# Input products of an LSTM in three bfloat16 parts, and i's first product moved behind g's

### What is the reference?

```python
xW = jnp.einsum('ntd,dg->ntg', x, Wx) + b          # x (2, 1024, 256), Wx (256, 1024)
c0 = jnp.zeros_like(h0)                            # h0 = cond_1024 (2, 256)
def step(carry, xw_t):
    prev_h, prev_c = carry
    a = xw_t + prev_h @ Wh                         # Wh (256, 1024)
    i = jax.nn.sigmoid(a[:, :Hdim])
    f = jax.nn.sigmoid(a[:, Hdim:2 * Hdim])
    o = jax.nn.sigmoid(a[:, 2 * Hdim:3 * Hdim])
    g = jnp.tanh(a[:, 3 * Hdim:])
    next_c = f * prev_c + i * g
    next_h = o * jnp.tanh(next_c)
    return ((next_h, next_c), next_h)
_, hs = jax.lax.scan(step, (h0, c0), jnp.swapaxes(xW, 0, 1))
return x + jnp.swapaxes(hs, 0, 1)
```

### Which lines change?

The input products read three exact bfloat16 parts of x and of Wx (the upper halves of the float32 words, the upper halves of the first remainder, and the second remainder). A block is now 32 steps; each of its 8 chunks takes 18 bfloat16 products of 64 columns, six in each of three steps, so that 24 of 32 steps hold six. VectorE cuts x once in a block and Wx once ahead of and in the first steps. In a step, i's first product with the new h no longer stands ahead of f's last four, but behind g's. f's and g's sums have two columns (before: three), and each of the two takes three addition products (before: two). The sums are cut by two VectorE operations a half group (before: four), h's low part uses tanh_o as it is, without VectorE's 1 + tanh_o, and the first step has its own float16 products and sums instead of float32 products. Sigmoids are halved in the tanhs' scale, not in the weights.

```diff
...
+SPREAD = 3
 LAG = 2
...
-            def put_beside(ps, g, u, start):
-
-                x = xw_sb[:, :, u // HALF, g, u % HALF]
-                pe.matmul(ps[:, :, 1:3], ident[:], x[:, :, 0:2], start=start, stop=False, skip_group_check=True)
-                return pe.matmul(ps[:, :, 2], ident[:], x[:, :, 2], start=False, stop=not start, skip_group_check=True)
-
-            def put_one(ps, g, u, start):
-                for part in range(X_PARTS):
-                    mm = pe.matmul(ps, ident[:], xw_sb[:, :, u // HALF, g:g + 1, u % HALF, part], start=(start and part == 0),
-                                   stop=(not start and part == X_PARTS - 1), skip_group_check=True)
+            def put(ps, g, r, u, start):
+
+                q = u // HALF
+                for part, sums in enumerate((upper(xw_whole[:, r, q]), upper(xw_left[:, q]), xw_rest[:, q])):
+                    x = sums.rearrange("p (m g) (u b) -> p m g u b", m=M, b=B)[:, :, g, u % HALF]
+                    mm = pe.matmul(ps, ident[:], x, start=(start and part == 0), stop=(not start and part == PARTS - 1),
+                                   skip_group_check=True)
                 return mm
...
+            def block_products(out, chunk, piece, first, last):
+
+                m, g = divmod(chunk, 4)
+                weights = (upper(wx_sb[:]), upper(wx_left[:]), wx_rest)
+                x = (upper(x_sb[:, LAG + first * U:LAG + last * U]), upper(x_left[:]), x_rest)
+                count = KD * PARTS * PARTS
+                for n in range(piece * count // SPREAD, (piece + 1) * count // SPREAD):
+                    k, parts = divmod(n, PARTS * PARTS)
+                    a, b = divmod(parts, PARTS)
+                    mm = pe.matmul(out, w_tile(weights[a], m, g, k), x[b][:, :, k], start=(n == 0), stop=(n == count - 1))
+                return mm
+
+            def step(r, u):
 
                 t = r * U + u
...
+                if t > 0:
+                    pe.wait_ge(f_sum_done, t)
+                put(f_ps[:, :, 1], F, r_next, u_next, True)
+                if t > 0:
+                    pe.wait_ge(g_sum_done, t)
+                put(g_ps[:, :, 1], G, r_next, u_next, True)
+                j, n = divmod(t - PRODUCTS, BLOCK * U)
+                if n < C * SPREAD and 0 <= j < len(blocks):
+
+                    chunk, piece = divmod(n, SPREAD)
+                    if n == 0:
+                        pe.wait_ge(x_rest_done, j + 1)
+                    if piece == 0:
+                        pe.wait_ge(wx_rest_done, KD - 1 + (min(chunk + 1, 4) if j == 0 else 4))
+                        pe.wait_ge(xw_read, C + C * j + chunk)
+                    mm = block_products(chunks_ps[:, chunk], chunk, piece, *blocks[j])
+                    if piece == SPREAD - 1:
                         mm.then_inc(xw_done, 1)
                 pe.wait_ge(cell_in_done, 2 * (t + 1))
-                put_one(i_ps, I, u_next, True)
+                put(i_ps[:, :, 0], I, r_next, u_next, True)
                 pe.wait_ge(tanh_o_done, t + 1)
-                put_one(o_ps, O, u_next, True)
-                pe.wait_ge(h_hi_done, 2 * (t + 1))
+                put(o_ps[:, :, 0], O, r_next, u_next, True)
+                pe.wait_ge(h_hi_done, t + 1)
                 low_weights(f_ps, F)
                 low_weights(g_ps, G)
-                high_part(i_ps, w_hi, I, last=1)
                 pe.wait_ge(h_lo_done, t + 1)
                 both_parts(f_ps, F).then_inc(f_done, 1)
                 both_parts(g_ps, G).then_inc(g_done, 1)
-                high_part(i_ps, w_hi, I, first=1)
+                high_part(i_ps, w_hi, I)
                 high_part(i_ps, w_lo, I)
                 low_part(i_ps, I).then_inc(i_done, 1)
                 high_part(o_ps, w_hi, O)
                 high_part(o_ps, w_lo, O)
...
-            pe.wait_ge(h0_scaled, 1)
-            pe.wait_ge(wh_halved, 1)
-            for g, ps in ((F, f_ps[:, :, 1]), (G, g_ps[:, :, 1]), (I, i_ps[:, :, 0]), (O, o_ps[:, :, 0])):
-                for m in range(M):
-                    for k in range(M):
-                        pe.matmul(ps[:, m], w_tile(wh_sb, m, g, k), h0_sb[:, k],
-                                  start=(m == 0 and k == 0), stop=False, skip_group_check=True)
+            pe.wait_ge(w_hi_done, M)
+            pe.wait_ge(h0_done, 1)
+            for g in range(4):
+                both_parts(first_ps[:, g], g, start=(g == 0))
...
-            put_beside(f_ps, F, 0, False).then_inc(f_done, 1)
-            put_beside(g_ps, G, 0, False).then_inc(g_done, 1)
-            put_one(i_ps, I, 0, False).then_inc(i_done, 1)
-            put_one(o_ps, O, 0, False).then_inc(o_done, 1)
-            pe.wait_ge(w_lo_done, 1)
+            for g in range(4):
+                put(first_ps[:, g, :, 2], g, 0, 0, False)
+            pe.wait_ge(w_lo_done, M)
+            for g in range(4):
+                mm = low_weights(first_ps[:, g], g)
+            mm.then_inc(first_done, 1)
...
             def cell_tanh(t):
                 act.wait_ge(c_done, t + 1)
                 act.activation(tanh_c, cell, ACT.Tanh, scale=0.5).then_inc(tanh_c_done, 1)
-                act.activation(low_by[:, :, 1], cell, ACT.Tanh, scale=0.5).then_inc(tanh_c_again, 1)
...
+                act.activation(low_by[:, :, 2], cell, ACT.Tanh, scale=0.5).then_inc(tanh_c_again, 1)
...
             def add_f(t):
 
-                dve.wait_ge(f_done, t + 1)
-                dve.tensor_tensor_scan(f_sums, sum_flat, f_cols, 0.0, ALU.mult, ALU.add).then_inc(f_sum_done, 1)
+                if t == 1:
...
+                dve.wait_ge(f_done, t)
+                dve.tensor_tensor_scan(f_sums, flat(sum_by), f_cols, 0.0, ALU.mult, ALU.add).then_inc(f_sum_done, 1)
 
             def add_g(t):
...
+            def cut_left(r, q):
...
+                dve.tensor_tensor(xw_left[:, q], xw_whole[:, r, q], upper(xw_whole[:, r, q]), ALU.subtract).then_inc(xw_left_done, 1)
...
+            def cut_rest(r, q):
...
+                dve.tensor_tensor(xw_rest[:, q], xw_left[:, q], upper(xw_left[:, q]), ALU.subtract).then_inc(xw_cut, 1)
...
+            CUTS = [cut_left, cut_rest]
...
+            def x_block_left(j):
+
+                dve.wait_ge(xw_done, 1 + C * j)
+                first, last = blocks[j]
+                x = x_sb[:, LAG + first * U:LAG + last * U]
+                dve.tensor_tensor(x_left[:], x, upper(x), ALU.subtract).then_inc(x_left_done, 1)
+
+            def x_block_rest(j):
+                dve.wait_ge(x_left_done, j + 1)
+                dve.tensor_tensor(x_rest[:], x_left[:], upper(x_left[:]), ALU.subtract).then_inc(x_rest_done, 1)
+
+            X_CUTS = [x_block_left, x_block_rest]
...
-            def open_o(t):
-                dve.wait_ge(tanh_o_done, t + 1)
-                dve.tensor_scalar(low_by[:, :, 2], o_tanh, 1.0, None, ALU.add).then_inc(h_hi_done, 1)
+                dve.tensor_tensor_scan(scan_out, scan_by, flat(scan_plus), 0.0, ALU.mult, ALU.add).then_inc(c_done, 1)
...
             def h_high(t):
 
                 dve.wait_ge(tanh_c_done, t + 1)
-                dve.scalar_tensor_tensor(out=h_parts[:, 1], in0=tanh_o[:], scalar=1.0,
-                                         in1=tanh_c.rearrange("p (m b) -> p m b", b=B),
+                dve.scalar_tensor_tensor(out=h_high_out, in0=tanh_o, scalar=1.0, in1=tanh_c,
                                          op0=ALU.add, op1=ALU.mult).then_inc(h_hi_done, 1)
...
-                if r < R - 1 and HALF <= u < HALF + len(CUTS):
-                    CUTS[u - HALF](r + 1, 0)
+                if u in (4, 6):
+                    CUTS[(u - 4) // 2](r, 1)
+                if r < R - 1 and u in (12, 14):
+                    CUTS[(u - 12) // 2](r + 1, 0)
+
+                j, n = divmod(t - 2, BLOCK * U)
+                if 0 <= j < len(blocks) and n < len(X_CUTS):
+                    X_CUTS[n](j)
+                if t in W_STEPS:
+                    at = GATES[W_STEPS.index(t)] * H
+                    weights_rest(KD - 1, at, at + H)
                 if u == U - 1 - LAG:
...
```

More of the change, by code:

```diff
@@ L19 @@
 AHEAD = 2
+BLOCK = 2
+PRODUCTS = 3
+SPREAD = 3
 LAG = 2
@@ L23 @@
 O, F, G, I = range(4)
-SLOTS = 4
 H_LOW = 2.0 ** 13
 W_TOP = 14
-X_PARTS = 3
+PARTS = 3
 LEAST = 2.0 ** -46
@@ L39, in lstm_residual @@
     UB = U * B
+    W_STEPS = [0, 1, 5, 7]
     STORES = [R // 2, R // 4 * 3, R - 2, R + 1]
@@ L55, in lstm_residual @@
         wx_sb = sb("wx_sb", [P, KD, 4 * H])
+        wx_left = sb("wx_left", [P, KD, 4 * H])
+        wx_rest = sb("wx_rest", [P, KD, 4 * H], BF16)
+        x_left = sb("x_left", [P, BLOCK * U, KD, B])
+        x_rest = sb("x_rest", [P, BLOCK * U, KD, B], BF16)
         wh_sb = sb("wh_sb", [P, M, 4 * H])
@@ L95, in lstm_residual, with flat, upper @@
         xw_ps = bank("xw_ps")
-        f_cols, g_cols = (a[:, 0:N * X_PARTS] for a in (f_bank, g_bank))
-        f_ps, g_ps = (a.rearrange("p (m b s) -> p m s b", m=M, s=X_PARTS) for a in (f_cols, g_cols))
+        def flat(columns):
```

(188 more changed lines are left out.)

135 lines of the change are left out of this document (40 added, 95 removed).

### Where does the old version spend its time?

The page is one execution under the profiler, slowest core; times in us unless marked ns, Lnnn a source line. Parts: engine busy times, 40 slices in busy tenths (PEclk is TensorE's granted clock), DMA queues, the critical chain, the costliest instruction groups (busy, mean ns, idle before and its releaser), DMA issues.

```text
span 1863.7 us, 123078 instructions
## 1 busy us (share of the span) xinstructions
PE 1848.1 (99%) x53210; PEld 1842.8 (99%) x53210; DVE 1329.0 (71%) x9825; ACT 920.8 (49%) x6645; POOL 5.8 (0%) x8
## 2 busy tenths in 40 slices
PE   8999999999999999999999999999999999999998
PEld 8999999999999999999999999999999999999997
DVE  5777777777777777777777777777777777777776
ACT  3445444555555554455454555444554445544543
POOL 1000000000000000000000000000000000000000
DMA  2000000000000000000000000000000000000000
GB/s 93 4 5 4 4 4 5 4 4 5 4 4 4 4 4 5 4 4 4 4 26 5 4 4 4 4 4 4 5 4 15 5 4 4 4 4 4 5 14 6
DMA packets 2241, 14.17 MB, mean 8 GB/s; under 512 B 416, under 2 KB 672, under 8 KB 1568
## 3 DMA queue, kind: packets, MB, share of 16 engines
q1 hardware_dynamic: 1696, 6.30, 0.9%
HBM read 4.20 MB, written 2.10 MB: 3 GB/s over the span
## 4 chain that ended last, share of the span: by engine, by line
PE 98%; DVE 1%; issue 0%; DMA 0%; ACT 0%; POOLq 0%; SPq 0%; POOL 0%; DVEq 0%
PE xw_ps L241 25%; PE o_ps L229 12%; PE i_ps L229 12%; PE f_ps L216 7%; PE f_ps L222 6%; PE g_ps L222 6%; PE g_ps L216 6%; PE o_ps L235 6%; PE i_ps L235 6%; PE o_ps L209 4%; PE i_ps L209 3%; PE f_ps L204 2%; PE g_ps L204 2%; PE g_ps L205 1%; PE f_ps L205 1%
## 5 line engine op out<-in xcount | busy, mean ns | idle before, releaser
L241 PE MATMUL xw_ps<-x_sb,wx_sb 128*128 128x32 f32 (+1 forms) x2016 | 616.5, 401 | 6.9 <-DVE wx_sb L366 6.9
L241 PEld LDWEIGHTS xw_ps<-x_sb,wx_sb 128*128 128x128 f32 x2016 | 505.9, 312 | 6.9 <-DVE wx_sb L366 6.9
L331 ACT ACTIVATE f_sum_ps<-f_sum_ps 128x4 f32<-128x4 f32 x1024 | 161.8, 158 | 668.6 <-DVE f_sum_ps L469 668.6
L229 PE MATMUL i_ps<-h_all,w_hi 128*128 128x2 f16 x4092 | 393.0, 165 | 0.0
L209 PEld LDWEIGHTS i_ps<-xw_sb,ident 128*128 128x128 bf16 x3072 | 372.9, 174 | 0.0
L469 DVE TENSOR_TENSOR_SCAN f_sum_ps<-sum_by,f_ps 128x12 f32<-128x12 f32 x1024 | 191.8, 187 | 242.2 <-PE f_ps L222 206.3
L229 PEld LDWEIGHTS i_ps<-h_all,w_hi 128*128 128x128 f16 x4092 | 266.2, 104 | 0.0
L491 DVE TENSOR_SCALAR low_by<-tanh_o 128x4 f32<-128x4 f32 x1024 | 176.4, 172 | 125.7
L216 PE MATMUL f_ps<-h_all,w_lo 128*128 128x2 f16 x4092 | 263.0, 169 | 1.9
L478 DVE SCALAR_TENSOR_TENSOR scan_plus<-f_sum_ps,c_half 128x4 f32<-128x4 f32 x1024 | 168.5, 165 | 121.6 <-ACT f_sum_ps L331 0.2
L222 PE MATMUL g_ps<-h_all,w_hi 128*128 128x4 f16 x4092 | 253.4, 168 | 0.0
(11 more groups left out here) (82 smaller groups left out, 4908.9 us busy)
## 6 DMA issues: line engine op xcount, KB each, us to landing
x_sb<-x_p SPq DMA_DIRECT2D x1, 1984.0 KB, 10.3
wx_sb<-w_x SPq DMA_DIRECT2D x1, 1024.0 KB, 5.2
wh_sb<-w_h SPq DMA_DIRECT2D x1, 1024.0 KB, 7.0
out_p<-out_sb SPq DMA_DIRECT2D x1, 1020.0 KB, 4.1
out_p<-out_sb SPq DMA_DIRECT2D x1, 512.0 KB, 2.9
out_p<-out_sb SPq DMA_DIRECT2D x1, 448.0 KB, 2.7
out_p<-out_sb SPq DMA_DIRECT2D x1, 68.0 KB, 1.6
x_sb<-x_p SPq DMA_DIRECT2D x1, 64.0 KB, 4.9
```

Of the source, the lines that this page charges most:

```text
L229: pe.matmul(ps[:, m, 0], w_tile(w, m, g, k), h_parts[:, 1, k], start=False, stop=False, skip_group_check=True)
L241: return pe.matmul(xw_ps[:, chunk * n * B:(chunk + 1) * n * B], w_tile(wx_sb, m, g, k), x_sb[:, ts, k, :], start=(k == 0), stop=(k == KD - 1))
L331: act.activation(tanh_f, f_sum, ACT.Tanh, scale=unscale_reg).then_inc(tanh_f_done, 1)
```

### How fast was the old version?

| what | value |
|---|---|
| time, median of 3 runs | 1863.07 us |
| the profiled execution: time, span | 1865.5 us, 1863.7 us |
| granted clock of TensorE | 1.00 |
| busy: TensorE / VectorE / ScalarE | 1848.1 / 1329.0 / 920.8 us |
| chain that ended last | TensorE 98%, VectorE 1% |
| input products (2016, with the first 32) | 616.5 us busy, 401 ns mean |
| products of h0 ahead of the first step | 13.83 to 20.76 us |
| first step's scan of f on VectorE | begins at 21.00 us |

### Did it help?

The kernel after the change takes 1881.55 us (median of 5 runs, 1881.14 to 1888.17) against 1862.91 us before (median of 5, 1862.27 to 1868.22). The profiled execution took 1888.17 us, its span is 1886.3 us, and the granted clock is 1.00 as before.

The account below looks back on a forecast made before the run. The loop from one step's h to the next was taken as the bound: 1863 us, less 10 for 0.01 us in each of 1,023 steps, less 3 at the start, gives 1850 us, range 1831 to 1866.

Parts of the forecast that it names:

- a hole of the loop: TensorE's idle time between o's additions and f's first products; 0.42 us of two float32 input products fit there without setting step length.
- the VectorE cuts of the weights: Ahead of the first step, VectorE gets the weight cuts and float32 products of h0 go: about 3 us less together.
- The products' price: Six bfloat16 input products of 64 columns in a step on TensorE: 0.2 to 0.4 us against 0.42 for two float32.
- the feared way to the slower side: bfloat16 products at 80 ns each delay f's first products about 0.1 us in 744 steps: near 1930 us; slower, chance 0.13.
- The loop's sum: Step from h to h: f's and i's branches equally long before the cell's scan; 0.01 us less, about 10 us in all.
- moves little: i's branch to the cell's scan: its last product stays number 28 of the step, so its tanh hardly shifts.
- the moved product and the shorter scan together: In each step, i's product behind g and f's scan shorter by four elements: 0.01 us of 0.03 us gained.
- a few ns: f's scan on the loop, shorter by four elements, frees a few ns more in a step.
- the 0.02 to 0.03: us by which i's product ahead of f's last four holds them back in each step; moving it behind g frees that.
- The start: Ahead of the first step, 6.8 us of float32 h0 products go and VectorE gets weight cuts: about 3 us less.

### Why was the prediction wrong?

Forecast were 1850 us, from 1831 to 1866, and a gain; the time is 1881.55 us, 1.0% over the time before.

- **The main cause: a wait that the prediction put at nothing.** The step that failed is the one by which the input products fit a hole of the loop and do not set its length. It counted how long the six bfloat16 products of a step last, 0.2 to 0.4 us, and took for granted that their inputs would be ready. x's last bfloat16 part is cut by VectorE at the end of a step, after that step's h, and the first products that need it stand in TensorE's program of the same step, ahead of all products with that h. TensorE waits there 29.4 us in 31 blocks, 0.95 us each, and the step is 2.74 us long in place of 1.79. With the products begun one step later and nothing else changed, the wait is gone and the kernel takes 29.2 us less, 1852.31 us in its fastest execution where it took 1881.55, and its mean is 0.46% under the kernel before (0.23 to 0.69%). The code of the change showed the wait (the products begin at step `PRODUCTS` = 3 of a block, behind a wait for `x_rest_done`, and the second cut of x is at step 2 + 1 of it, behind h in VectorE's program); the profile before could not. The prediction named the VectorE cuts of the weights, and left out those of x.

- **The products' price was right, and the feared way to the slower side did not come.** The prediction gave the six products 0.2 to 0.4 us and feared that products with weights and inputs at every second place might cost 80 ns each, a figure that no row gave, 1930 us in all. They stand 0.05 us apart and take 0.31 us where the two float32 products took 0.42; the ones that read the weights at every second place are not slower than those with packed weights, 241 to 242 ns busy against 242 with the same x part. The Trainium skill's page TensorE: Matmul & The Clock Gate, in Weight-path perf modes — Fast Weight Load (FWL) and DoubleRow, says that the fast load reads weights packed or strided; the trace agrees in so far as both take the same time, 116 to 117 ns for strided and 116 ns for packed ones ahead of the same x part.

- **The loop's sum was right in its mechanism.** It said that two branches of the step, f's (scan, tanh, carry) and i's (tanh), are equally long ahead of the cell's scan, so that moving i's first product with the new h from ahead of f's last four to behind g's would bring little. That holds to within 0.02 us: before the change f's branch ends that much later. With the wait removed, the step is the same 1.787 us whether i's first product stands ahead of f's four or behind g's (1852.66 us, and 1852.31 us in the fastest execution): moving it hands the end from f's branch to i's. That i's branch "moves little" is the weak point: i's tanh comes 0.012 us later with the product behind g's (1.180 us after h's high part against 1.168), which takes up the gain. With i's four products with the low parts of the weights left out, i's branch is shorter, and only then does the move pay: 1838.54 us behind g's, 1851.88 us ahead of f's.

- **Where the step did gain, another term did it.** The prediction gave the step 0.01 us for the moved product and the shorter scan together; without the wait it is 1.797 - 1.787 = 0.010 us, so the two agree by luck. With i's product put back ahead of f's four the step is as short, so the move is not the source. From the start of f's scan to f's tanh the time fell by 0.010 us to 0.212, the scan having 8 elements in place of 12 (187 to 179 ns): the term called "a few ns" comes to 0.010 us, the whole gain; that the shorter scan alone made it is not shown, as no run put the longer one back. And the product ahead of f's last four costs 0.013 us in a step, not the 0.02 to 0.03 by which TensorE's starts move.

- **The start was about right.** 3 us less were forecast; the new h of the second step is there 3.6 us sooner (its high part begins at 21.42 us against 25.06).

- **How the profile hid the wait.** TensorE is busy 99% before and 97% after, and 96 to 98% of the chain that ended last is its own. Before the change it is busy for all of 30 us in a stretch with input products (1000 to 1030 us) and for 27.79 of 30 us in one without (1806 to 1836 us), while the step is 1.797 us in both. The Trainium skill's page Perfetto Trace Analysis, in Identifying the Most-Contended Engine, says that matmul busy time is not a good measure of how close TensorE is to its roofline (the most that it could do), because matmuls are pipelined; this case agrees in so far as the input products took the busy share from 93 to 100% and did not lengthen the step. The list of waits named the line and the 29.4 us at once.

### What carries over to other kernels?

When work is moved into a hole of another engine's loop, ask first when its inputs are ready, in the order of both engines' programs: a part that is cut last in a step, for products that stand first in the same step, stops the loop even though each fits its hole. One step more between producer and consumer was worth 29 us here. Before a product is moved off one of two branches that end together, look at the other: here the end went from one to the other and the step stayed at 1.787 us.

### What was not expected of the hardware?

A scan with 8 elements in place of 12 lasts 179 ns against 187, but the tanh behind it starts 10 ns sooner. f's four products with both parts of h, begun 0.026 us sooner, are spread over 0.119 us to g's first in place of 0.106, so half of the gain is lost there. The loss is at the first of the four: its weight load starts 0.052 us after VectorE's low part of h ends, some 0.011 us later than a product that does not need the low part starts its load in the same place. And i's tanh on ScalarE, freed of its last products, began 0.073 us after the start of g's tanh and no sooner: four products less on TensorE, 0.11 us, brought it forward by 0.030 us.
